# A Mamba block beside a mixture of experts: W2 loaded in four parts, after the first two gathers have landed

### What is the reference?

```python
# mamba: for each of 512 channels e and 16 states n, along the sequence
h = exp(d_l[:, :, None] * A) * h + (d_l * x_l)[:, :, None] * b_l[:, None, :]
y_l = einsum('ben,bn->be', h, c_l)
...
# moe: 2 of 8 experts for each token, gates from a softmax
h = einsum('td,edf->etf', xf, W1)          # W1, V1: 8 x 256 x 512
v = einsum('td,edf->etf', xf, V1)
out = einsum('etf,efd->etd', silu(h) * v, W2)   # W2: 8 x 512 x 256
y = einsum('te,etd->td', comb, out)
```

### Which lines change?

W2 is cut by experts into four parts of two experts each. SyncE issues the first part in `MF`, after it has waited for both of the first two gathers (`ld_xs`) as well as for the index, and the other three behind units 2, 3 and 4 of chunk 2. Row loads that come due between them stand between them in SyncE's order. TensorE waits for all four parts before its first product with W2.

```diff
+W2_PARTS, W2_FIRST = 4, 1
...
 def pieces(c):
...
+    if c == 2:
+        for k in range(1, W2_PARTS):
+            at[W2_FIRST + k].append(("LW", k))
...
+            def load_w2(k):
+
+                at = slice(k * EXPERTS // W2_PARTS, (k + 1) * EXPERTS // W2_PARTS)
+                sp.dma_start(w2[:, :].rearrange("p (e k f) -> p e k f", e=EXPERTS, k=FF // P)[:, at],
+                             W2.rearrange("e (k p) f -> p e k f", p=P)[:, at]).then_inc(ld_w2, 16)
+
...
                 elif kind == "MF":
 
                     sp.wait_ge(idx_set, 2)
-                    sp.dma_start(w2[:, :].rearrange("p (e k f) -> p e k f", e=EXPERTS, k=FF // P), W2.rearrange("e (k p) f -> p e k f", p=P)).then_inc(ld_w2, 16)
+                    for i in range(2):
+                        sp.wait_ge(ld_xs[i], 16)
+                    load_w2(0)
+                elif kind == "LW":
+                    load_w2(piece[1])
...
                     if j == 0:
-                        pe.wait_ge(ld_w2, 16)
+                        pe.wait_ge(ld_w2, 16 * W2_PARTS)
```

### Where does the old version spend its time?

The page is one execution under the profiler, slowest core; times in us unless marked ns, Lnnn a source line. Parts: engine busy times, 40 slices in busy tenths (PEclk is TensorE's granted clock), DMA queues, the critical chain, the costliest instruction groups (busy, mean ns, idle before and its releaser), DMA issues. The chain is left out here.

```text
span 1261.3 us, 19377 instructions
## 1 busy us (share of the span) xinstructions
PE 1066.1 (85%) x5406; PEld 797.6 (63%) x5406; DVE 1153.9 (91%) x2103; ACT 1035.5 (82%) x2223; POOL 1010.4 (80%) x626
## 2 busy tenths in 40 slices
PE   4378486488899989899999999999999999988866
PEld 3267375365667666576767666676766667666655
DVE  5886788789999999999999999999999999999995
ACT  4797398589898898989888898989889898988853
POOL 1498177668898988889898988889899898988764
PEclk8686687799999999999999999999999999999987
DMA  7466822745445454555545464554545555544545
GB/s 230 142 223 213 304 93 84 234 139 151 146 128 151 134 168 133 150 145 154 141 137 148 134 164 138 148 151 134 151 136 156 146 154 151 142 136 122 152 141 180
DMA packets 87112, 195.04 MB, mean 155 GB/s; under 512 B 11184, under 2 KB 47152, under 8 KB 86928
## 3 DMA queue, kind: packets, MB, share of 16 engines
q1 hardware_dynamic: 69008, 171.18, 40.8%
q0 software_dynamic: 17712, 22.55, 11.1%
q10 hardware_dynamic: 288, 0.07, 0.0%
HBM read 171.22 MB, written 26.48 MB: 157 GB/s over the span
## 5 line engine op out<-in xcount | busy, mean ns | idle before, releaser
L795 POOL TENSOR_TENSOR part<-hb,bcr 128x1024 f32<-128x1024 f32 x256 | 618.3, 2427 | 163.1 <-DVE hb L1197 128.9
L1197 DVE TENSOR_TENSOR_SCAN hb<-aexp,carry,bps 128x256 f32<-128x256 f32 x768 | 544.2, 732 | 18.3 <-ACT aexp L561 18.3
L561 ACT ACTIVATE aexp<-delta,Am 128x256 f32<-128x256 f32 x1024 | 443.4, 501 | 7.1 <-DVE hb L1197 3.9
L896 PE MATMUL yps<-idn,part 128*128 128x128 f32 x2048 | 294.8, 285 | 79.8 <-POOL part L795 62.9
L1178 DVE TENSOR_TENSOR bps<-ups,bcr 128x512 f32<-128x512 f32 x512 | 345.1, 674 | 7.3 <-DVE hb L1197 2.9
L896 PEld LDWEIGHTS yps<-idn,part 128*128 128x128 f32 x2048 | 247.3, 146 | 154.8 <-POOL part L795 75.7
L1197 DVE TENSOR_TENSOR_SCAN hb<-aexp,bps 128x256 f32<-128x256 f32 x256 | 167.2, 673 | 14.8 <-ACT aexp L561 14.6
L1093 PE MATMUL bankX<-w,scr 128*128 x568 | 139.0, 389 | 19.1 <-ACT scr L735 18.1
L1059 PE MATMUL bankH<-w,scr 128*128 x284 | 135.6, 600 | 3.0 <-issue 2.5
L1083 PE MATMUL bankV<-v,scr 128*128 x284 | 134.3, 595 | 1.8 <-ACT xin L615 1.3
L857 POOL DMA_INDIRECT acc<-scr,idx x71 | 113.9, 1605 | 21.8 <-issue 11.1
(11 more groups left out here) (181 smaller groups left out, 1620.1 us busy)
## 6 DMA issues: line engine op xcount, KB each, us to landing
bcr<-brows SPq DMA_DIRECT2D x256, 512.0 KB, 3.9
w<-in_W SPq DMA_DIRECT2D x2, 4096.0 KB, 21.4
xch<-in_x SPq DMA_DIRECT2D x16, 256.0 KB, 4.5
w<-in_x SPq DMA_DIRECT2D x4, 1024.0 KB, 10.1
xt<-scr SPq DMA_DIRECT2D x16, 256.0 KB, 2.6
acc<-scr SPq DMA_DIRECT2D x16, 256.0 KB, 2.8
v<-in_V SPq DMA_DIRECT2D x1, 4096.0 KB, 15.7
acc<-mst POOLq DMA_DIRECT2D x15, 256.0 KB
```

The costliest lines, as they stand in the source:

```text
L561: nc.scalar.activation(aexp[:, w % EXP_SLOTS, i, :], delta[:, c % 2, e, :], ACT.Exp, scale=Am[:, e, n:n + 1]).then_inc(s_a, 1)
L795: nc.gpsimd.tensor_tensor(part[:, slot:slot + 2, :, :], hb[:, state:state + 2, :, :], bcr[:, row:row + 2, CH:2 * CH].unsqueeze(2).to_broad ...
L896: mm = pe.matmul(yps[:, s, i * P:(i + 1) * P], part[:, w % (2 * PART_PAIRS), i, s * P:(s + 1) * P], idn[:, :], start=(n == 0 and s == 0 an ...
L1197: v.tensor_tensor_scan(hb[:, w % STATE_SLOTS, i, :], aexp[:, w % EXP_SLOTS, i, :], bps[w % 2][:, i, :], first, ALU.mult, ALU.add).then_inc ...
```

### What were the times without the change?

| | |
|---|---|
| time, median of 3 | 1262.56 us (1261.25 to 1265.09) |
| profiled execution: time, span | 1263.08 us, 1261.3 us |
| busy: TensorE, VectorE, ScalarE, GpSimd | 85%, 91%, 82%, 80% |
| VectorE busy, 230 to 240 us, 240 to 250 us, 250 to 260 us | 8.99, 3.44, 7.17 of 10 us |
| VectorE busy, 300 to 500 us, 500 to 1200 us | 192.35 of 200 us, 676.95 of 700 us |
| DMA rate, 230 to 240 us, 240 to 250 us, 250 to 260 us | 133, 345, 254 GB/s |
| load of W2: issued, size, to landing | 237.60 us, 4096 KB, 17.0 us |

### What did the forecast say?

It took the start of the expert phase to be bound by one gather; 5 us won, perhaps half a microsecond of new waits, written as 1262.6 - 4.8, gave 1257.8 us, 1255.0 to 1261.8 in 8 cases of 10.

### What happened to the run time?

New time over old: 0.9962, so close to no change.

| | before | after |
|---|---|---|
| time, median | 1262.56 us (1261.25 to 1265.09) | 1258.68 us (1255.76 to 1259.07) |
| ratio | | 0.9962, 95% interval 0.9948 to 0.9975 |
| profiled execution: time, span | 1263.08 us, 1261.3 us | 1255.76 us, 1253.9 us |

What follows compares the result with a forecast made beforehand.

Steps and rivals of the forecast that it cites:

- The kernel waits there for one gather: Start of expert phase: TensorE stands 15.3 us for the first gather, ScalarE 11.5 us behind TensorE, VectorE 6.6 us behind ScalarE.
- The gather would land in 3.0 to 3.8 us and VectorE's wait shrink to between 1 and 2 us: First gather, without W2 beside it: lands at about 241 to 241.7 us, not 246.45, removing about 5 us from the chain.
- W2, some 5 us later, would still be in time, with some 4 us to spare: W2 starts near 243 us and lands near 260; its first reader, TensorE, moves from 269.68 to about 264.7 us.
- The third gather and the row loads meet W2, but are wanted later, so that nothing is lost: Loads beside the delayed W2: they now meet it but are wanted later; none lost, perhaps half a microsecond of new waits.
- strongest case for slower: Parts and row loads delay each other, W2 lands near 272 us, TensorE stands some 8 us; about 1267 us.
- What is won early is kept: From 300 us on VectorE is busy 96% or more until the last 60 us, so it keeps its early gain.
- The size of the sum: Whole kernel: 5 us won, none lost, perhaps half a microsecond of new waits.
- Its last step: Whole kernel: the forecast time taken as 1262.6 - 4.8, about 1257.8 us.

### Why was the prediction right, and what it left out?

The main cause of the gain is that the first gather no longer shares the DMA engines with W2: TensorE could use it 3.0 us after its issue and not 8.6 us, and VectorE stood 1.0 us for what follows and not 6.6 us. The prediction said so, and gave 1257.8 us where 1258.68 us were measured. Holding W2 back alone kept only part of the gain (ratio 0.9989, 0.9979 to 0.9999): the row loads must not stand behind all of W2 either, which the cut and the spreading see to, and to these the prediction gave no part. Point by point:

- **The kernel waits there for one gather.** Right. TensorE stood 15.3 us for it before and 9.3 us after, ScalarE 11.5 and 5.9 us, VectorE 6.6 and 1.0 us, each released by the one before it.
- **The gather would land in 3.0 to 3.8 us and VectorE's wait shrink to between 1 and 2 us.** Right at the short end: 3.0 us, against 8.6 us before, and 1.0 us. With 1 MB of W2 beside the gather and no wait, the gather took 5.5 us and VectorE stood 3.4 us; with W2 cut in four, all four parts issued before the gather had landed, 7.7 and 5.7 us, and the kernel was not faster (ratio 1.0001, 0.9988 to 1.0013). So the gather's delay goes with the bytes that lie beside the gather. The Trainium skill says on its page "DMA: Bandwidth & Descriptors", in "Queues, rings and completion order", that each DMA engine takes turns between its queues, packet by packet. The trace agrees as far as it can show it: the gather, issued from GpSimd, took 8.6 us beside a transfer of SyncE that took 17.0 us, so it was slowed and did not stand behind all of it.
- **W2, some 5 us later, would still be in time, with some 4 us to spare.** Right: its last part landed at 258.6 us and the first product with it ran at 262.31 us, 3.7 us later. With W2 not loaded at all, that product came 26.4 us after the gather's issue, against 26.3 us with the change, and the kernel took 0.9960 of the time before, the change 0.9962.
- **The third gather and the row loads meet W2, but are wanted later, so that nothing is lost.** True of the kernel as changed: TensorE took the third gather's rows at 260.37 us, 16.3 us after their issue, without a wait. For the row loads it was luck as far as the prediction's reasons go: it named no row for them, gave the cut and the spreading no part in it, and in its strongest case for slower saw in the parts and the row loads between them a danger. They are what keeps the row loads on time. With only the wait for the gathers added, W2 in one transfer, the gather landed just as early, but the next row load was issued behind 4 MB, landed 15.4 us later, and VectorE stood 2.85 us for it; that kernel took 0.9989 of the time before (0.9979 to 0.9999). With the wait and the cut but all four parts issued back to back, VectorE stood 4.68 us for the same load. Before the change that load took 13.2 us too and nobody saw it, since VectorE, held up by the gather, arrived 3.4 us after it. With the whole change the load stands behind one part only, landed in 7.0 us at 247.9 us, and was wanted at 251.94 us. A later one, issued behind all four parts at 248.65 us, landed 11.2 us after that, by the order of the loads some 1.5 us before VectorE's product with it, so the room left is small. The same section of the Trainium skill says that each engine works off one queue's descriptors in ring order. The trace agrees: with W2 in one transfer behind the wait, the row load that SyncE issued 0.6 us after W2 landed 1.3 us after it.
- **What is won early is kept.** Right: from the start to the middle of chunk 2 the profiled execution won 5.57 us, and it was some 1 us further ahead, not behind, at the last chunk. That lies within the spread: from the middle of chunk 2 to the last chunk the eight kernels' profiled executions took 931.6 to 933.1 us.

The size of the sum held as well: about 5 us predicted, 5.57 us in the stretch, and 4.8 us (3.2 to 6.6) in the time of the kernel. Its last step was loose: 5 us won less half a microsecond of new waits is 4.5 us and not the 4.8 us that were subtracted, and no such new wait showed in the stretch, where the 5.57 us are VectorE's shorter wait alone. The 1267 us of its case for slower are likewise more than its own terms make, 1257.8 and 8 us. The part that stays open is smaller than the gain: two variants had a stretch 2.0 and 3.0 us shorter than before in the profiled execution (wait and cut without spreading; cut and spreading without the wait), and neither was clearly faster over several executions (ratios 1.0001 and 0.9992). It was not tried whether waiting for the first of the two gathers would be enough.

### What carries over to other kernels?

When a small transfer that an engine waits for meets a bulk load, hold the bulk load back until the small one has landed, if its first reader has the slack; the price is read from the slack of that reader, not from the bulk load's length. Then look at what stands behind the bulk load in its own queue: a stall may hide that those transfers are late, and taking the stall away turns them into the next wait, unless the bulk load is cut and they are let in between. A wait that the profile puts down to "issue" on an instruction that reads a DMA's tile is worth checking against that DMA's landing.

### What did the runs show of the hardware?

TensorE's clock did not rise equally soon after the stall. TensorE in stretches of 2 us, with the whole change and then with only the wait for the gathers added, W2 in one transfer (window, length, busy us and matmuls, granted clock, DMA share, GB/s), and in each its first product with W1:

```profile
238.00:240.00 2.00, 0.95 (x5) 0.50 0.37 117
240.00:242.00 2.00, 2.00 (x11) 0.50 0.17 47
242.00:244.00 2.00, 2.00 (x7) 0.94 0.96 299
...
242.06 2.02 PE L1073 MATMUL bankH<-w,scr 128*128 x4
```

```profile
242.00:244.00 2.00, 2.00 (x10) 0.50 0.21 66
244.00:246.00 2.00, 2.00 (x8) 0.50 0.87 285
246.00:248.00 2.00, 2.00 (x4) 0.50 0.95 323
248.00:250.00 2.00, 2.00 (x12) 1.00 1.07 376
...
244.96 3.41 PE L1061 MATMUL bankH<-w,scr 128*128 x4
```

With the whole change TensorE began to work at 239.05 us, and its clock rose from 1.2 to 2.4 GHz (granted clock 0.50 to 1.00) soon after 242 us, some 3 us later. With only the wait added it began at 241.94 us and was at 1.2 GHz until 248 us, some 6 us, after a wait of about the same length (9.3 and 8.8 us). The first product with W1 took 2.02 us in the one and 3.41 us in the other, and VectorE waited 0.26 us and 1.65 us for what follows from it. The length of the wait does not sort the kernels: with the wait and W2 in four parts back to back TensorE stood 8.8 us and that product took 1.98 us, and with the next row load ahead of W2 in one transfer it stood 9.5 us and the product took 3.21 us. So stalls of equal length cost 1.4 us more or less by when the clock comes back. Each kernel has one trace, so it is not shown whether the rise falls as early in its other executions; up to 1.4 us of a difference between two stretches may be the clock's.
